# Squares of the step sizes in a selective scan: from GpSimd to ScalarE, behind each head's decay

## The chip, the cores and the metric

One core of a Trainium2 chip runs the whole program in one launch. The metric is the time of the launch on the device in microseconds (us), the median of its runs. The engines are TensorE (PE in the profile, its weight loads PEld), VectorE (DVE), ScalarE (ACT), GpSimd (POOL) and SyncE (SP), each with its own in-order queue; they meet through semaphores only.

## What is computed

A small language-model tower over 8 sequences of 1024 tokens, width 512: an embedding lookup in a table with 64 adapted rows, then a selective scan block, then a feed-forward block on the 128 highest-scored tokens of each sequence. The part around the change is this (cut from the reference; b sequences, l tokens, h = 32 heads, n = 128 states):

```
B_ssm, C_ssm, delta_bias = split(x @ Wx)          # n, n and h columns
gate  = sigmoid(x @ Wg + bg)
delta = softplus(delta_bias[..., :, None] + B_ssm[..., None, :])    # b, l, h, n
hst   = exp(d_t * A) * hst + d_t * d_t            # for each token, per head and state
y     = einsum('blhn,bln->blh', hs, C_ssm)
out   = ((y[..., None] + xg * Dp) .reshape(...) * gate) @ Wo
```

Behind it stand the residual, a layer norm, top-128 routing, gelu(fx @ W1 + b1) @ W2 + b2 on the chosen rows, and a scatter-add. For every head and state there is a step size d_t, its decay exp(d_t * A), and its square d_t * d_t, which is what the scan adds.

## The kernel before

The work is cut by sequence. `one(b, ...)` is a pass that each engine's program has in its own form; the passes -1 to 9 are called one after another (`passes`), and in a pass several sequences are in flight: `pre` makes the projections and gates of sequence b+1, `ssm` scans sequence b, `post` gates, multiplies by Wo and normalises sequence b-1, and `ffn` routes and runs the feed-forward of sequence b-2. Passes 3 to 6 are one hardware loop. Only passes 0 to 7 hold a scan.

Within a pass all engines go through the same 32 steps, one per head h, and what is not the scan is hung on fixed steps: tile t of `pre` starts at step 4 + 3t, tile t of `post` at 6 + 3t, the sixteen weight chunks of the feed-forward at steps 9 to 16 and 18 to 25. That table of steps is the order of the work; every engine's queue follows it, and no engine looks past an instruction that waits.

For the scan, step h of pass b (i = 32 b + h) consists of:

- TensorE, L629: two matmuls spread head h+1's bias over the 128 states, into a ring of three PSUM buffers.
- VectorE, L939: two multiplications by exp_b write `u`, slot h % 4, in halves of 512 tokens. A slot is written again only when decay and square of four heads earlier are done (`s_a`, `s_x`, L934 and L935).
- ScalarE, L535: Ln(1 + u) in place, which makes `u` the step size; it counts `s_d`. A little later in the same step comes `decay(h - 1)`, L478: exp(a_t * u) into `decay`, slot (h - 1) % 2, which waits for the scan of two heads before.
- GpSimd, L399: u * u into `states` (the tensor `x` of the program), which has two groups of four heads; the first head of a group waits until TensorE has contracted the group that lay there before (`s_y`). It counts `s_x`.
- VectorE, L901: `scan(b, h - 2)`, in place over `states`. It waits for the decay (L899) and for the square (L900) of its head.
- TensorE, L641: `contract`, once a group of four heads is scanned, in two halves; VectorE picks the diagonal blocks (L916) and sums them (L921).

The scans of heads 30 and 31 are run at the head of the next pass. Between the passes VectorE writes a flag, and each of ScalarE and VectorE reads it and takes one of two versions of the pass; the data here take the one without `careful`.

GpSimd's other work in a pass: the gathers of the rows of sequence b+1 (L370) and of their adapted versions (L378), xn times dp_row (L411), q_xd plus y (L426), q_gate times q_xd (L430), q_h plus x2 (L434), and the gather and scatter of the feed-forward (L443, L450). VectorE's other long instructions: the subtractions L949 and L956 of the split-precision operands, which wait for the roundings xt_hi (L543) and yt_hi (L550) of ScalarE; xn (L985), the clamp of the gate (L989), x2 (L1007), the logit (L1013), the routing (L842 to L892). ScalarE's other work: copies out of PSUM (L488, L495 to L497, L508, L586), gate (L501, L571, L573), small norm factors (L563, L565, L580, L582), and one Gelu per pass between two table loads (L589, L590).

The few lines that set the decay and the scan:

```
act.activation(a[:, h % ASLOTS, :], u[:, h % USLOTS, :], ACT.Exp, scale=a_t[:, h:h + 1]).then_inc(s_a, 1)
wait(dve, s_a, i + 1)
wait(dve, s_x, i + 1)
dve.tensor_tensor_scan(s, a[:, h % ASLOTS, :], s, 0.0, ALU.mult, ALU.add).then_inc(s_scan, 1)
```

Of the kernel before, what the change touches and what calls it, by code (L numbers as in the profile page):

```python
# [18 lines left out]
ALU = mybir.AluOpType  # L19
ACT = mybir.ActivationFunctionType  # L20
# [4 lines left out]
H, N = 32, 128  # L25
# [11 lines left out]
GROUP = 4  # L37
GROUPS = H // GROUP
BLK = 32
USLOTS, ASLOTS, RING = 4, 2, 3  # L40
# [28 lines left out]
def build(nc, ids, W, delta_t, train_row, train_col, Wx, Wg, bg, Wo, A_t, Dp, Wr, br, W1, b1_t, W2, b2, out):  # L69
# [7 lines left out]
    with ctx:  # L77
        def sb(name, shape, dt=F32):
            return ctx.enter_context(nc.sbuf_tensor(name, shape, dt))

        def sem(name):
            return ctx.enter_context(nc.semaphore(name))
# [29 lines left out]
        u = sb("u", [N, USLOTS, L])  # L112
        a = sb("decay", [N, ASLOTS, L])
        x = sb("states", [N, 2, GROUP, L])
# [49 lines left out]
        s_bc, s_u, s_d, s_a, s_x = sem("bcast_done"), sem("u_ready"), sem("d_ready"), sem("a_ready"), sem("x_ready")  # L164
        s_scan, s_y, s_pick, s_yr, s_yn = sem("scan_done"), sem("contracted"), sem("picked_ready"), sem("y_ready"), sem("y_now_ready")
# [32 lines left out]
        def wait(eng, s, value):  # L198

            if not isinstance(value, int) or value > 0:  # L200
                eng.wait_ge(s, value)
# [142 lines left out]
        def _(pool):  # L344
# [37 lines left out]
            def one(b, pre=False, ssm=False, before=False, post=False, ffn=False):  # L382
# [7 lines left out]
                    pool.tensor_copy(row_now[:, :], row_i[:, col]).then_inc(s_idn, 1)  # L390
                    pool.wait_ge(s_idn, 2 * (b + 1) + 2)
                for h in range(H):
                    if ssm:

                        i = H * b + h
                        wait(pool, s_d, i + 1)
                        if h % GROUP == 0:
                            wait(pool, s_y, 2 * (GROUPS * b + h // GROUP - 1))
                        pool.tensor_tensor(x[:, h // GROUP % 2, h % GROUP, :], u[:, h % USLOTS, :], u[:, h % USLOTS, :],  # L399
                                           ALU.mult).then_inc(s_x, 1)  # L400
                    if pre:
                        for p in range(TILES // 2):
                            if h == gather_step(p):
# [43 lines left out]
                    if ffn and h == chunk_step(CHUNKS - 1) + 3:  # L447
# [4 lines left out]
                            .then_inc(s_sc, 16)  # L452

            passes(pool, one)


        @block.scalar
        def _(act):
# [3 lines left out]
            def one(b, pre=False, ssm=False, before=False, post=False, ffn=False, careful=False):  # L462
# [11 lines left out]
                def decay(h):  # L474
                    i = H * b + h
                    wait(act, s_d, i + 1)
                    wait(act, s_scan, i - 1)
                    act.activation(a[:, h % ASLOTS, :], u[:, h % USLOTS, :], ACT.Exp, scale=a_t[:, h:h + 1]).then_inc(s_a, 1)  # L478

                for h in range(H):  # L480

                    if pre:
# [68 lines left out]
                    if ssm:  # L551
                        if h:
                            decay(h - 1)
                        if h == 5:
                            wait(act, s_y, 2 * GROUPS * b)
                            act.activation(cc[:, :], c_raw[:, :], ACT.Copy).then_inc(s_cc, 1)
# [33 lines left out]
                            act.preload_act_table_set(NATURAL_LOG_EXP)  # L590
                if ssm:
                    decay(H - 1)
                if ssm and not careful:
                    act.sem_inc(s_abs, 2 * H)
                    act.sem_inc(s_l1, H)

            passes(act, either(act, one))


# [483 lines left out]
```

## Time and profile before

| | |
|---|---|
| device time, median of 3 runs | 2286.15 us (2279.81 to 2293.24) |
| span of the profiled execution, first to last instruction | 2283.0 us |
| VectorE busy | 1917.3 us (84%), 2460 instructions |
| TensorE matmul / weight load busy | 1458.4 us (64%) / 1003.8 us (44%) |
| GpSimd busy | 1211.5 us (53%), 707 instructions |
| ScalarE busy | 929.8 us (41%), 1497 instructions |
| mean granted TensorE clock | 0.774 of full speed |

A share of busy time is an average over the whole span: the first 134 us (constants and pass -1) and the last 213 us or so (passes 8 and 9) hold no scan. The page gives no other time for the profiled execution than its span, so sums are made against 2283.0 us. An instruction that started and then could not get on counts as busy, so what the table shows as VectorE's work may hold waiting; this is seen only in the durations of single instructions.

### The profile page before, as it was taken

Reading aid. Unit: us, or ns where it says so; the run is one execution under the profiler, and the core shown is the slowest. Engines: PE = TensorE matmul, PEld = TensorE weight load, DVE = VectorE, ACT = ScalarE, POOL = GpSimd, SP = SyncE. Lnnn points to the kernel's source line nnn. Section 1 sums busy time; section 2 is a strip of 40 time slices with the busy share of each in tenths; the row PEclk is TensorE's granted clock in tenths of the full one; section 3 lists DMA queues with packets and bytes.
Section 4 is the critical chain, followed back from the end, with each engine's and each line's share of the span. In section 5 each row is a group of like instructions: output and inputs, shape, how many; then the busy total and the mean of one; then the engine's idle time right before and its main releaser. Section 6 shows DMA issues by size and latency. Waiting matters only on the chain.

```text
span 2283.0 us, 28433 instructions
## 1 busy us (share of the span) xinstructions
PE 1458.4 (64%) x9186; PEld 1003.8 (44%) x9186; DVE 1917.3 (84%) x2460; ACT 929.8 (41%) x1497; POOL 1211.5 (53%) x707
## 2 busy tenths in 40 slices
PE   2746646774588628883488627883488636764735
PEld 1634424552375416651375415652366414533523
DVE  6159988998999988997999979997999989996250
ACT  0344544453355424643255424643256423530201
POOL 3245656675467536764477536763467525661210
PEclk9868867796699758995599757995599856875968
DMA  3211102232145212541145212442235311522624
GB/s 115 85 42 61 47 24 93 83 107 70 61 136 183 84 60 84 183 136 57 61 139 176 80 61 81 167 150 62 69 125 169 95 47 57 165 78 79 216 79 133
DMA packets 140705, 228.36 MB, mean 100 GB/s; under 512 B 18240, under 2 KB 51520, under 8 KB 140516
## 3 DMA queue, kind: packets, MB, share of 16 engines
q1 hardware_dynamic: 128436, 205.02, 27.1%
q0 software_dynamic: 12080, 21.15, 4.0%
q8 instruction: 79, 1.29, 0.2%
q14 instruction: 110, 0.90, 0.1%
HBM read 156.74 MB, written 86.11 MB: 106 GB/s over the span
## 4 chain that ended last, share of the span: by engine, by line
DVE 44%; issue 28%; PE 10%; POOL 9%; DMA 5%; ACT 3%; DVEq 1%; SPq 0%; POOLq 0%; ACTq 0%
DVE states L901 15%; DVE u L939 8%; POOL states L399 3%; DVE gate L989 3%; DVE x L1007 3%; PE ps_t L614 2%; DVE picked L916 2%; POOL q_xd L426 2%; DVE xn L985 2%; DVE stats L999 1%; DVE one_hot L861 1%; POOL emb L378 1%; DMA q_xd<-skip 1%; DVE q_h L997 1%; PE ps_p L614 1%
## 5 line engine op out<-in xcount | busy, mean ns | idle before, releaser
L399 POOL TENSOR_TENSOR states<-u 128x1024 f32<-128x1024 f32 x256 | 612.1, 2392 | 699.6 <-ACT u L535 672.7
L901 DVE TENSOR_TENSOR_SCAN states<-decay,states 128x1024 f32<-128x1024 f32 x256 | 705.8, 2757 | 69.1 <-issue 56.0
L629 PE MATMUL ps_e<-exp_db,head_sel 64*128 64x512 f32 x512 | 257.1, 558 | 467.9 <-DVE u L939 345.6
L535 ACT ACTIVATE u<-u 128x1024 f32<-128x1024 f32 x256 | 270.7, 1057 | 488.1 <-DVE u L939 486.8
L629 PEld LDWEIGHTS ps_e<-exp_db,head_sel 64*128 64x128 f32 x512 | 101.8, 223 | 609.1 <-DVE u L939 418.0
L939 DVE TENSOR_TENSOR u<-ps_e,exp_b 128x512 f32<-128x512 f32 x512 | 327.5, 681 | 20.1 <-PE ps_e L629 19.0
L478 ACT ACTIVATE decay<-u,a_t 128x1024 f32<-128x1024 f32 x256 | 292.1, 1141 | 12.9 <-DVE states L901 12.9
L641 PE MATMUL ps_y<-states,c_now 128*32 128x128 f32 x4096 | 183.0, 335 | 29.8 <-DVE picked L916 29.4
L641 PEld LDWEIGHTS ps_y<-states,c_now 128*32 128x32 f32 x4096 | 135.1, 133 | 80.8 <-issue 60.6
L426 POOL TENSOR_TENSOR q_xd<-q_xd,y_now 128x512 f32<-128x512 f32 x64 | 105.2, 1643 | 94.9 <-DMA q_xd<-skip 93.5
L740 PE MATMUL ps_f<-fxt,ffn_w 128*128 128x128 f32 x1024 | 131.6, 284 | 23.3 <-DMA ffn_w<-W 17.7
L747 PE MATMUL ps_f<-ffn_w,hid 128*128 128x512 f32 x256 | 129.8, 633 | 19.2 <-DMA ffn_w<-W 11.8
L740 PEld LDWEIGHTS ps_f<-fxt,ffn_w 128*128 128x128 f32 x1024 | 124.8, 198 | 31.8 <-DMA ffn_w<-W 18.8
L614 PE MATMUL ps_t<-wg_hi,xt_hi 128*128 128x512 f32 x256 | 125.7, 491 | 0.0
L411 POOL TENSOR_TENSOR xn<-xn,dp_row 128x512 f32<-128x512 f32 x64 | 96.1, 1501 | 42.4 <-PE ps_t L662 41.9
L614 PE MATMUL ps_t<-wg_hi,xt_lo 128*128 128x512 f32 x256 | 115.9, 453 | 0.0
L614 PE MATMUL ps_b<-wo_hi,yt_hi 128*128 128x512 f32 x256 | 112.1, 438 | 5.6 <-DVE yt_lo L956 5.6
L614 PE MATMUL ps_t<-wg_lo,xt_hi 128*128 128x512 f32 x256 | 114.3, 447 | 0.0
L378 POOL DMA_INDIRECT emb<-adapted,row_now x64 | 87.0, 1359 | 47.6 <-DMA emb<-W,id_now 34.1
L614 PE MATMUL ps_p<-wx_hi,xt_hi 128*128 128x320 f32 x256 | 98.8, 386 | 19.4 <-DVE xt_lo L949 18.3
L430 POOL TENSOR_TENSOR q_gate<-q_gate,q_xd 128x512 f32<-128x512 f32 x64 | 98.9, 1545 | 10.9 <-DMA q_gate<-gates 2.3
L614 PE MATMUL ps_b<-wo_hi,yt_lo 128*128 128x512 f32 x256 | 103.7, 405 | 0.0
(166 smaller groups left out, 2875.3 us busy)
## 6 DMA issues: line engine op xcount, KB each, us to landing
ffn_w<-W SPq DMA_DIRECT2D x128, 512.0 KB, 4.3
embedded<-emb SPq DMA_DIRECT2D x64, 256.0 KB, 2.5
skip<-xn SPq DMA_DIRECT2D x64, 256.0 KB, 3.7
gates<-gate SPq DMA_DIRECT2D x64, 256.0 KB, 4.0
q_xd<-skip SPq DMA_DIRECT2D x64, 256.0 KB, 3.8
q_gate<-gates SPq DMA_DIRECT2D x64, 256.0 KB, 4.1
q_h<-embedded SPq DMA_DIRECT2D x64, 256.0 KB, 2.9
normed<-x SPq DMA_DIRECT2D x64, 256.0 KB, 3.6
```

The costliest lines, as they stand in the source:

```text
L378: pool.indirect_dma_start(emb[:, t % 4, :], None, adapted_dram, bass.IndirectOffsetOnAxis(row_now[:, t:t + 1], 0), bounds_check=TRAIN - 1, ...
L399: pool.tensor_tensor(x[:, h // GROUP % 2, h % GROUP, :], u[:, h % USLOTS, :], u[:, h % USLOTS, :], ALU.mult).then_inc(s_x, 1)
L426: pool.tensor_tensor(g, g, y_now[:, t, :].unsqueeze(2).broadcast_to([P, H, HD]), ALU.add).then_inc(s_ym, 1)
L478: act.activation(a[:, h % ASLOTS, :], u[:, h % USLOTS, :], ACT.Exp, scale=a_t[:, h:h + 1]).then_inc(s_a, 1)
L535: act.activation(u[:, h % USLOTS, :], u[:, h % USLOTS, :], ACT.Ln, bias=1.0).then_inc(s_d, 1)
L614: last = pe.matmul(psum, lhs[:, k, :], rhs[:, k, :], start=(k == 0 and j == 0), stop=(k == KC - 1 and j == 2 and not more))
L629: pe.matmul(ps_e[:, k % RING, :], head_sel[:, h:h + 1].broadcast_to([2 * H, P]), edb[:, DM * half:DM * half + DM], start=True, stop=True). ...
L641: last = pe.matmul(ps_y[BLK * q:BLK * q + BLK, P * j:P * j + P], cc[:, BLK * k:BLK * k + BLK], x[:, g % 2, :, BLK * k:BLK * k + BLK], star ...
L740: last = pe.matmul(ps_f[:, col:col + P], w[:, k, P * f:P * f + P], fxt[:, k, :], start=(k == 0), stop=(k == KC - 1))
L747: last = pe.matmul(ps_f[:, :], hid[:, f, :], w[:, j, :], start=(f == 0), stop=(f == FT - 1))
L901: dve.tensor_tensor_scan(s, a[:, h % ASLOTS, :], s, 0.0, ALU.mult, ALU.add).then_inc(s_scan, 1)
L939: dve.tensor_tensor(u[:, h % USLOTS, cols], ps_e[:, (2 * h + half) % RING, :], eb[:, cols], ALU.add if careful else ALU.mult).then_inc(s_u, 1)
```

## The change

GpSimd no longer computes u * u. ScalarE does it with its Square function, in a new helper `square(h)`, called straight behind `decay(h)`, with the same two waits (the step size `s_d`, and for the first head of a group the contraction `s_y`) and the same count `s_x`.

```diff
                 for h in range(H):
-                    if ssm:
-
-                        i = H * b + h
-                        wait(pool, s_d, i + 1)
-                        if h % GROUP == 0:
-                            wait(pool, s_y, 2 * (GROUPS * b + h // GROUP - 1))
-                        pool.tensor_tensor(x[:, h // GROUP % 2, h % GROUP, :], u[:, h % USLOTS, :], u[:, h % USLOTS, :],
-                                           ALU.mult).then_inc(s_x, 1)
                     if pre:
...
                     act.activation(a[:, h % ASLOTS, :], u[:, h % USLOTS, :], ACT.Exp, scale=a_t[:, h:h + 1]).then_inc(s_a, 1)
+
+                def square(h):
+                    i = H * b + h
+                    wait(act, s_d, i + 1)
+                    if h % GROUP == 0:
+                        wait(act, s_y, 2 * (GROUPS * b + h // GROUP - 1))
+                    act.activation(x[:, h // GROUP % 2, h % GROUP, :], u[:, h % USLOTS, :], ACT.Square).then_inc(s_x, 1)
...
                         if h:
                             decay(h - 1)
+                            square(h - 1)
...
                 if ssm:
                     decay(H - 1)
+                    square(H - 1)
```

ScalarE's queue in a pass with all parts, one step in which a tile of `post` is rounded. Before:

```order
L535 ACTIVATE u<-u 128x1024 [waits u_ready]
L550 ACTIVATE yt_hi<-ps_b 128x512 [waits wo_done,post_t]
L478 ACTIVATE decay<-u,a_t 128x1024 [waits scan_done,d_ready]
L571 ACTIVATE gate<-gate 128x512 [waits gate_min]
L573 ACTIVATE gate<-gate 128x512 [waits gate_ln]
L580 ACTIVATE rstd<-mv,small 128x1 [waits mv2_ready]
L582 ACTIVATE rstd<-rstd 128x1 [waits lnv2_ready]
```

The same stretch of ScalarE's queue with the change (its lines are numbered 1 or 8 lower):

```order
L534 ACTIVATE u<-u 128x1024 [waits u_ready]
L549 ACTIVATE yt_hi<-ps_b 128x512 [waits wo_done,post_t]
L470 ACTIVATE decay<-u,a_t 128x1024 [waits scan_done,d_ready]
L477 ACTIVATE states<-u 128x1024 [waits d_ready]
L571 ACTIVATE gate<-gate 128x512 [waits gate_min]
L573 ACTIVATE gate<-gate 128x512 [waits gate_ln]
L580 ACTIVATE rstd<-mv,small 128x1 [waits mv2_ready]
L582 ACTIVATE rstd<-rstd 128x1 [waits lnv2_ready]
```

One instruction (L477) stands between the decay and what followed it; nothing else moved. Both programs have 17 table loads in ScalarE's queue, at the same places.

GpSimd's queue in such a pass, some steps in the first third. Before:

```order
L411 TENSOR_TENSOR xn<-xn,dp_row 128x512 [waits pre_t]
L399 TENSOR_TENSOR states<-u 128x1024 [waits d_ready] x2
L370 DMA emb<-W,id_now 128x512 [waits xn_ready,rows_spilled_even]
L370 DMA emb<-W,id_now 128x512
L426 TENSOR_TENSOR q_xd<-q_xd,y_now 128x512 [waits y_now_ready,post_load_xg]
L430 TENSOR_TENSOR q_gate<-q_gate,q_xd 128x512 [waits y_gated,post_load_even]
L399 TENSOR_TENSOR states<-u 128x1024 [waits d_ready]
L378 DMA emb<-adapted,row_now 128x512 [waits rows_even]
```

The same with the change:

```order
L403 TENSOR_TENSOR xn<-xn,dp_row 128x512 [waits pre_t]
L370 DMA emb<-W,id_now 128x512 [waits xn_ready,rows_spilled_even]
L370 DMA emb<-W,id_now 128x512
L418 TENSOR_TENSOR q_xd<-q_xd,y_now 128x512 [waits y_now_ready,post_load_xg]
L422 TENSOR_TENSOR q_gate<-q_gate,q_xd 128x512 [waits y_gated,post_load_even]
L378 DMA emb<-adapted,row_now 128x512 [waits rows_even]
```

The squares are gone and with them the wait for the step size that tied GpSimd to ScalarE head by head; the gathers, and the sums and products of the other sequences, stand in the same order with their own waits.

## Rows read from the trace of the kernel before

**Rows 1.** Page, part 1: busy us (share of the span) xinstructions of each engine.
```profile
PE 1458.4 (64%) x9186; PEld 1003.8 (44%) x9186; DVE 1917.3 (84%) x2460; ACT 929.8 (41%) x1497; POOL 1211.5 (53%) x707
```
**Rows 2.** Windows, one per pass: stretch us, PE, PEld, DVE, ACT, POOL busy, PEclk, DMA share, GB/s.
```profile
807.40:1067.60 260.20, 175.78 (x1148) 121.90 (x1148) 237.92 (x302) 115.75 (x187) 151.13 (x87) 0.78 0.34 108
1067.60:1326.90 259.30, 175.33 (x1148) 121.90 (x1148) 237.72 (x303) 115.74 (x187) 149.93 (x87) 0.78 0.34 108
```
**Rows 3.** Waits of VectorE: us in total, times, longest us.
```profile
DVE xt_lo L949 <- ACT xt_hi L543: 58.8, 14, 10.3
...
DVE states L901 <- issue: 56.0, 7, 11.7
DVE yt_lo L956 <- ACT yt_hi L550: 38.0, 16, 7.2
DVE q_h L997 <- PE ps_b L614: 23.0, 7, 5.8
DVE u L939 <- PE ps_e L629: 19.0, 17, 1.8
...
DVE states L901 <- ACT decay L478: 11.2, 27, 1.0
...
DVE states L901 <- POOL states L399: 1.6, 1, 1.6
```
**Rows 4.** Lines, VectorE and GpSimd: shapes xcount | busy us, mean ns | idle before, releasers.
```profile
L901 DVE TENSOR_TENSOR_SCAN states<-decay,states 128x1024 f32<-128x1024 f32 x256 | 705.8, 2757 | 69.1 <-issue 56.0 <-ACT decay L478 11.2 <-POOL states L399 1.6
L399 POOL TENSOR_TENSOR states<-u 128x1024 f32<-128x1024 f32 x256 | 612.1, 2392 | 699.6 <-ACT u L535 672.7 <-issue 26.3
```
**Rows 5.** Timeline of VectorE and GpSimd, 1213 to 1226 us: start us, us, line, tiles.
```profile
1213.03 2.28 DVE L901 TENSOR_TENSOR_SCAN states<-decay,states 128x1024 f32<-128x1024 f32 x1
...
1218.78 3.90 DVE L901 TENSOR_TENSOR_SCAN states<-decay,states 128x1024 f32<-128x1024 f32 x1
...
1218.65 1.88 POOL L399 TENSOR_TENSOR states<-u 128x1024 f32<-128x1024 f32 x1
```
**Rows 6.** Timeline of VectorE: first and last scan stretched behind a square (59 in all).
```profile
200.45 3.42 DVE L901 TENSOR_TENSOR_SCAN states<-decay,states 128x1024 f32<-128x1024 f32 x1
...
2051.08 3.97 DVE L901 TENSOR_TENSOR_SCAN states<-decay,states 128x1024 f32<-128x1024 f32 x1
```
**Rows 7.** Lines, VectorE's clamp of the gate and x2, mean over all.
```profile
L989 DVE TENSOR_SCALAR gate<-gate 128x512 f32<-128x512 f32 x64 | 89.5, 1399 | 6.6 <-ACT gate L501 6.6
...
L1007 DVE TENSOR_SCALAR x<-q_h,mv,rstd 128x512 f32<-128x512 f32 x64 | 75.7, 1182 | 0.6 <-ACT rstd L582 0.6
```
**Rows 8.** Timeline of VectorE: one of each while GpSimd runs nothing.
```profile
125.43 0.43 DVE L989 TENSOR_SCALAR gate<-gate 128x512 f32<-128x512 f32 x1 [6.60 <-ACT gate L501]
...
1155.72 0.52 DVE L1007 TENSOR_SCALAR x<-q_h,mv,rstd 128x512 f32<-128x512 f32 x1
```
**Rows 9.** Lines, ScalarE: Ln and decay.
```profile
L535 ACT ACTIVATE u<-u 128x1024 f32<-128x1024 f32 x256 | 270.7, 1057 | 488.1 <-DVE u L939 486.8 <-issue 0.7
L478 ACT ACTIVATE decay<-u,a_t 128x1024 f32<-128x1024 f32 x256 | 292.1, 1141 | 12.9 <-DVE states L901 12.9
```
**Rows 10.** Timeline of ScalarE and VectorE around 1133 us: a scan released by its decay.
```profile
1132.08 1.14 ACT L478 ACTIVATE decay<-u,a_t 128x1024 f32<-128x1024 f32 x1
...
1133.25 2.29 DVE L901 TENSOR_TENSOR_SCAN states<-decay,states 128x1024 f32<-128x1024 f32 x1 [0.34 <-ACT decay L478]
```
**Rows 11.** Lines, GpSimd's other instructions on 128x512.
```profile
L426 POOL TENSOR_TENSOR q_xd<-q_xd,y_now 128x512 f32<-128x512 f32 x64 | 105.2, 1643 | 94.9 <-DMA q_xd<-skip 93.5 <-POOL y_now L416 0.6
L430 POOL TENSOR_TENSOR q_gate<-q_gate,q_xd 128x512 f32<-128x512 f32 x64 | 98.9, 1545 | 10.9 <-DMA q_gate<-gates 2.3 <-POOL q_xd L426 0.4
L411 POOL TENSOR_TENSOR xn<-xn,dp_row 128x512 f32<-128x512 f32 x64 | 96.1, 1501 | 42.4 <-PE ps_t L662 41.9
L434 POOL TENSOR_TENSOR q_h<-q_h,x 128x512 f32<-128x512 f32 x64 | 93.9, 1468 | 14.2 <-DVE x L1007 14.2
```
**Rows 12.** Timeline of ScalarE: a table load.
```profile
693.35 1.28 ACT L589 ACT_TABLE_LOAD   x1
```

## Prediction

> **What bounds the kernel.** I read the page's busy times first [rows 1]: no engine is full over the span, VectorE comes nearest with 84%. The share by pass is more telling: in the windows of two passes of the hardware loop [rows 2] VectorE is busy 238 of 260 us, TensorE 175, GpSimd 150, ScalarE 116. So a steady pass is VectorE's, with some 22 us of gaps. What are they? In the waits of VectorE [rows 3] the largest that recurs is "issue" in front of a scan, 7 times, 56.0 us in all: the start of a new pass, which this change leaves alone. Then come waits for products and roundings of TensorE and ScalarE (58.8, 38.0, 23.0 and 19.0 us). For a square it waited once, 1.6 us, for a decay 27 times, 11.2 us in all. By the waits alone, then, taking the squares from GpSimd would bring next to nothing.
>
> The durations tell another story. The scan takes 2757 ns in the mean [rows 4], but 2.28 us when nothing disturbs it [rows 5]. In the same rows a scan that starts at 1218.78, 0.13 us after a square of GpSimd began, takes 3.90 us. The square lasts 1.88 us and ends at 1220.53; 2.28 us more is 1222.81, and the scan ends at 1222.68. So it stood still, "busy", until GpSimd was done. The clamp of the gate and x2 do the same: 1399 and 1182 ns in the mean [rows 7] against 0.43 and 0.52 us while GpSimd runs nothing [rows 8]. GpSimd pays too: its square takes 1.88 us alone and 2392 ns in the mean [rows 4, 5].
>
> **The change, part by part.**
>
> *VectorE's standing still, removed.* The sizes over the span: scan 256 x (2757 - 2280) ns = 122 us; clamp 64 x (1399 - 430) = 62 us; x2 64 x (1182 - 520) = 42 us [rows 4, 5, 7, 8]. I went through VectorE's whole timeline and set each instruction that was over its undisturbed time beside the GpSimd instruction that was running when it started. Counting xn, the logit and the routing as well, 248 instructions lose 294 us, and 159 of them, with 189 us, stand behind a square: 59 scans (first and last in [rows 6], 72 us), 43 of x2 (42 us), 22 clamps (33 us), 22 of xn (24 us), 13 others (18 us). Check by another way: squares are 612 of GpSimd's 1211.5 busy us [rows 1, 4], 51%, and 51% of 294 is 150 us. I take **-189 us**, since the count looks at the very instructions, and keep 150 as the other end.
>
> *ScalarE's 256 new instructions.* The trace has no Square. The nearest row is Ln on the same 128x1024 tile, 1057 ns; the decay with its scale from memory takes 1141 ns [rows 9]. I take 1.06 us: 271 us in all, 34 per pass, so ScalarE goes to 150 of some 240 us. That fits; it waits 486.8 us for `u` alone [rows 9]. What lands on the path is the scan's wait. The scan of a head runs when its decay is done, and now the square, 1.06 us later, must be done too. 27 scans already wait for their decay [rows 3], like the one in [rows 10], and would wait the full 1.06: 29 us. In the timeline 44 scans start within 1.1 us of the end of their decay, nearly all at steps 0 and 5 to 10 of a pass, where ScalarE is held up by products of TensorE; filling each to 1.1 us gives **+40 us**. The upper end: of the 256 decays, 120 are followed by ScalarE's next instruction less than 1.1 us after their end, and if each of these passed its delay on, 120 x 1.06 = 127 us. The lower end is 29.
>
> *What follows in ScalarE's queue* (gate, the norm factors, copies out of PSUM) comes up to 1.06 us later. A norm factor for x2 is used a step later, and a step has at least a scan of 2.28 us, which covers it: 0. Where two instructions of ScalarE gate VectorE, at xt_hi and yt_hi, they stand ahead of the decay in their step and wait for TensorE.
>
> *TensorE comes closer.* A pass shorter by some 24 us leaves TensorE's 175 us in about 240. Its waits for roundings and of VectorE for its products are 58.8 + 38.0 + 23.0 + 19.0 = 139 us over the span now [rows 3]; the xt_lo part has only 14 waits, up to 10.3 us, and most of those belong to pass -1, which has no squares. Between 0 and 60 us come on top; I take **+25**, as the steps 7 to 17, a third of a pass, leave TensorE little idle.
>
> *GpSimd's other instructions* keep stopping VectorE: 294 - 189 = 105 us now. They are 4 x 64 sums and products of 105.2, 98.9, 96.1 and 93.9 us [rows 11], besides gathers. No longer queued behind squares, they start earlier and may hit more or less often: -20 to +40, I take **+12**. What GpSimd issues otherwise, gathers and the scatter, comes no later than before; its wait for the step size is gone. SyncE's queue is the same.
>
> *The new wait inside ScalarE.* At the first head of each group it waits for a contraction. GpSimd made the same wait a step earlier and its trace shows no time lost on TensorE there: 0.
>
> Sum: -189 + 40 + 25 + 12 = -112 us, to a span of 2283.0 - 112 = 2171. The median of the runs is 3.15 us above that span, so I forecast 2174 us.
>
> *A rule that speaks against it.* The table loads in the trace take 1.28 us [rows 12] and there are 17 in either program, so Square is taken to run with the tables that Ln and Exp already use. The Trainium skill, page "ScalarE: Activation LUTs", section "Table sets: the hidden batching unit", names relu, copy, identity and abs as what every set holds, and not Square, and the same page puts a switch at about 2.66 us; by that, two switches per head would add an estimated 512 x 2.66 = 1362 us and the sum would be a slowdown to some 3500 us. No run here shows a switch for Square.
>
> **The rivals.**
>
> *A: half is given back.* Steps 5 to 12 of a pass turn on TensorE and ScalarE, not on VectorE. Of the 189 us, 38 fall there; if they bring nothing, ScalarE's delay is 84 us, midway between 40 and 127, and TensorE takes 40, the sum is -151 + 84 + 40 + 12 = -15; with milder values of each it lies anywhere from -75 to -12. For it: ScalarE and TensorE lie close together there, and one delay feeds the other. Against: in steps 13 to 31 VectorE has next to no waits, and most of the gain is there. Result 2211 to 2274, with -75 to -34 likelier.
>
> *B: the stops only change their cause.* If each of the 256 other instructions stopped VectorE for its whole 1.26 us of undisturbed length, that would be 323 us in place of the some 98 they cost now: +225, and with -189 + 40 the change does nothing that was meant: near 2286, no measurable change (less than 0.5%, 11 us, which is about what a measurement of this kernel can tell). For it: the mechanism is the same for every GpSimd instruction. Against: they depend on VectorE and DMA, not on a free GpSimd. By the Trainium skill, page "SBUF — State Buffer", section "Who interferes with whom", whoever issues first gets the shared ports for the whole instruction; that is how the stopped scan above reads, and it makes rival B possible.
>
> *C: ScalarE becomes the bound, slower.* If ScalarE's chain Ln, decay, square were what a step waits for, all 271 us would land on it: 271 - 189 = +82, about 2368 us. It decides once the squares delay a head by more than 189 / 256 = 0.74 us in the mean. For it: ScalarE runs ahead of nothing at steps 7 to 12, where it has no idle time before Ln. Against: three instructions make 1.06 + 1.14 + 1.06 = 3.26 us, less than u (1.28) and scan (2.28), the least a step costs VectorE, and the mean step is 260 / 32 = 8.1 us. A table switch that the order does not show would be 512 x 1.28 = 655 us by [rows 12]; I give it 0.01.
>
> *D: more gain than 165 us*, when ScalarE's delay and TensorE's both vanish: down to 2097.
>
> **How the numbers follow.** Forecast (2121 to 2211) 0.64; A 0.16; B, no change, 0.08; C with the table switch 0.08; D 0.04. The range must hold 0.8: the forecast, of A the part down to a gain of 34 us (0.13), and of D what reaches to a gain of 171 (0.03), so 2115 to 2252. Faster by over 0.5%: 0.64 + 0.16 + 0.04 = 0.84; within: 0.08; slower: 0.08.
>
> **What would show it.** Right: scans near 2.45 us in the mean, clamp and x2 well under 1 us, no VectorE instruction stretched except behind GpSimd's lines L403 to L426 (its sums and products, renumbered); GpSimd at about 600 us busy, ScalarE at 1200; Square near 1.06 us; VectorE's busy time down by about 180, its waits up by 60 or so, mostly scans on the square at steps 5 to 10 and at the start of a pass. Wrong: scans that wait for squares in the rest of the pass, which is C; a clamp as slow as before, which is B; more than 17 table loads.

## The result, and the profile after

| | before | with the change |
|---|---|---|
| device time, median (range) | 2286.02 us (2279.81 to 2293.24) | 2089.19 us (2081.30 to 2094.64) |
| ratio, 95% interval | | 0.9138 (0.9107 to 0.9169) |
| span of the profiled execution | 2283.0 us | 2092.2 us |
| VectorE busy / the rest of the span | 1917.3 / 365.7 us | 1715.3 / 376.9 us |

The change takes 197 us off, 8.6%. The forecast was 2174 us, a gain of 112, in a range that ended at 2115. The sign and what pays, VectorE's stops behind the squares, were right; the size was not. The measured time lies below the range and even below my rival D's 2097.

The page of the changed kernel, part 1, against [rows 1]: busy us (share of the span) xinstructions.

```profile
PE 1420.3 (68%) x9186; PEld 982.8 (47%) x9186; DVE 1715.3 (82%) x2460; ACT 1160.4 (55%) x1753; POOL 583.8 (28%) x451
```

VectorE runs the same 2460 instructions in 202 us less of busy time. GpSimd loses 628 us, more than its 612 us of squares, and ScalarE gains 231, less than the 268 of its new line, since its instructions overlap a little where they follow each other closely. The windows of two passes of the hardware loop, against [rows 2] (a pass goes from one exp_db of VectorE to the next):

```profile
960.50:1196.60 236.10, 169.94 (x1148) 118.53 (x1148) 211.12 (x303) 144.65 (x219) 74.03 (x56) 0.79 0.38 119
1196.60:1431.10 234.50, 168.99 (x1148) 118.03 (x1148) 211.19 (x302) 144.60 (x219) 73.79 (x55) 0.79 0.39 119
```

The passes are some 235 us long now, against 260. ScalarE is at 145 us, near the 150 forecast. TensorE is at 169 to 170 us for the same 1148 matmuls, where it had 175 to 176; its mean granted clock is 0.79, where it was 0.78. VectorE's waits, against [rows 3] (us in total, times, longest):

```profile
DVE states L902 <- issue: 60.5, 7, 12.1
...
DVE xt_lo L950 <- ACT xt_hi L542: 55.3, 8, 10.3
DVE states L902 <- ACT states L477: 41.4, 38, 2.0
DVE yt_lo L957 <- ACT yt_hi L549: 31.0, 12, 7.9
DVE q_h L998 <- PE ps_b L615: 22.0, 7, 4.7
DVE u L940 <- PE ps_e L630: 12.0, 9, 1.8
```

The scans now wait 38 times for the square, 41.4 us; the 11.2 us for the decay and the 1.6 for a square of GpSimd are gone, so 29 us of it are new. The waits that hang on TensorE, for which I had added 25 us, fell instead: 58.8 + 38.0 + 23.0 + 19.0 = 139 us before, 55.3 + 31.0 + 22.0 + 12.0 = 120 now. The lines of the instructions that had been stopped, against [rows 4, 7] and, for L477, [rows 9]: shapes xcount | busy us, mean ns | idle before.

```profile
L902 DVE TENSOR_TENSOR_SCAN states<-decay,states 128x1024 f32<-128x1024 f32 x256 | 606.5, 2370 | 103.0 <-issue 60.5 <-ACT states L477 41.4
...
L477 ACT ACTIVATE states<-u 128x1024 f32<-128x1024 f32 x256 | 268.1, 1047 | 0.0
...
L1014 DVE CUSTOM_DVE_ANT_0 one_hot<-x,wr_row,small 128x512 f32<-128x512 f32 x64 | 87.3, 1365 | 2.3
...
L1008 DVE TENSOR_SCALAR x<-q_h,mv,rstd 128x512 f32<-128x512 f32 x64 | 43.2, 674 | 0.6 <-ACT rstd L582 0.6
...
L990 DVE TENSOR_SCALAR gate<-gate 128x512 f32<-128x512 f32 x64 | 37.4, 585 | 6.6 <-ACT gate L500 6.6
```

The scan is at 2370 ns in the mean, 90 above its undisturbed 2.28 us, where it had been 477 above. The clamp fell from 1399 to 585 ns, x2 from 1182 to 674. Of the long instructions only the logit (L1014) rose, from 1100 to 1365. Counted over the whole timeline as in the prediction, VectorE is still stopped for 93 us, where it was 294. Square takes 1047 ns and never waits.

So at first sight there is 201 us less of standing still, and 11 us more of everything else. Two things are hidden in that: why the stops fell by more than the squares' own 189, and why 29 us of new waits for ScalarE show only as 11 in the sum.

### The profile page after: what moved, and what is told of

Its sections match the earlier page's. It is cut to its first block, busy times and chain, and to the rows that moved or that the text cites. A ratio compares the mean times of both kernels' runs of the same rounds, so it can differ in the third digit from the quotient of the medians.

```text
span 2092.2 us, 28304 instructions
## 1 busy us (share of the span) xinstructions
PE 1420.3 (68%) x9186; PEld 982.8 (47%) x9186; DVE 1715.3 (82%) x2460; ACT 1160.4 (55%) x1753; POOL 583.8 (28%) x451
## 4 chain that ended last, share of the span: by engine, by line
DVE 40%; PE 25%; issue 23%; ACT 8%; DMA 2%; DVEq 1%; POOL 1%; ACTq 0%; POOLq 0%; SPq 0%
DVE states L902 13%; DVE u L940 7%; PE ps_t L615 6%; PE ps_y L642 3%; DVE picked L917 2%; PE ps_p L615 2%; ACT decay L470 2%; ACT states L477 2%; PE ps_e L630 2%; PE ps_b L615 2%; PE ps_f L748 2%; PE ps_f L741 2%; DVE one_hot L862 2%; DVE stats L1000 1%; DVE one_hot L859 1%
## 5 line engine op out<-in xcount | busy, mean ns | idle before, releaser
L902 DVE TENSOR_TENSOR_SCAN states<-decay,states 128x1024 f32<-128x1024 f32 x256 | 606.5, 2370 | 103.0 <-issue 60.5
L630 PE MATMUL ps_e<-exp_db,head_sel 64*128 64x512 f32 x512 | 250.4, 548 | 380.8 <-DVE u L940 262.6
L940 DVE TENSOR_TENSOR u<-ps_e,exp_b 128x512 f32<-128x512 f32 x512 | 327.3, 680 | 13.5 <-PE ps_e L630 12.0
L477 ACT ACTIVATE states<-u 128x1024 f32<-128x1024 f32 x256 | 268.1, 1047 | 0.0
L418 POOL TENSOR_TENSOR q_xd<-q_xd,y_now 128x512 f32<-128x512 f32 x64 | 78.6, 1228 | 493.5 <-DMA q_xd<-skip 492.0
L426 POOL TENSOR_TENSOR q_h<-q_h,x 128x512 f32<-128x512 f32 x64 | 103.9, 1624 | 180.9 <-DVE x L1008 180.9
L615 PE MATMUL ps_t<-wg_hi,xt_hi 128*128 128x512 f32 x256 | 117.8, 460 | 0.0
L378 POOL DMA_INDIRECT emb<-adapted,row_now x64 | 82.6, 1291 | 114.1 <-DMA emb<-W,id_now 100.3
L615 PE MATMUL ps_t<-wg_hi,xt_lo 128*128 128x512 f32 x256 | 109.5, 428 | 0.0
L615 PE MATMUL ps_t<-wg_lo,xt_hi 128*128 128x512 f32 x256 | 108.8, 425 | 0.0
```

The lines of the kernel that those rows point to most:

```text
L426: pool.tensor_tensor(q_h[:, t % 2, :], q_h[:, t % 2, :], x2[:, t % 2, :], ALU.add).then_inc(s_base, 1)
L477: act.activation(x[:, h // GROUP % 2, h % GROUP, :], u[:, h % USLOTS, :], ACT.Square).then_inc(s_x, 1)
L615: last = pe.matmul(psum, lhs[:, k, :], rhs[:, k, :], start=(k == 0 and j == 0), stop=(k == KC - 1 and j == 2 and not more))
L630: pe.matmul(ps_e[:, k % RING, :], head_sel[:, h:h + 1].broadcast_to([2 * H, P]), edb[:, DM * half:DM * half + DM], start=True, stop=True). ...
L940: dve.tensor_tensor(u[:, h % USLOTS, cols], ps_e[:, (2 * h + half) % RING, :], eb[:, cols], ALU.add if careful else ALU.mult).then_inc(s_u, 1)
```

## The experiments

Each kernel was timed against the kernel before on the same chip. That kernel's median there was 2287.8 to 2289.4 us, where it was 2286.0 beside the changed kernel, so differences of a few us between runs are not read. Each ratio is known to about 0.003, 6 or 7 us, so a difference between two runs is known to about 10 us; taken from the ratios, the 34, 23 and 27 us read below for GpSimd's waits, the logit and the square ahead would be 30, 28 and 31. Edits are against the changed kernel; "stopped" is the time of VectorE above its undisturbed durations, counted over each trace as in the prediction.

| run | median us | ratio to before (95%) | stopped, us |
|---|---|---|---|
| the change | 2089.2 | 0.914 (0.911 to 0.917) | 93 |
| no squares at all | 2055.2 | 0.899 (0.896 to 0.901) | 97 |
| GpSimd waits for each head | 2123.7 | 0.927 (0.924 to 0.930) | 118 |
| squares on both engines | 2304.4 | 1.007 (1.004 to 1.009) | 288 |
| squares twice on ScalarE | 2152.7 | 0.940 (0.938 to 0.943) | 97 |
| even heads on GpSimd | 2195.1 | 0.959 (0.956 to 0.961) | 203 |
| sum behind the logit | 2065.9 | 0.902 (0.898 to 0.905) | 71 |
| square one head ahead | 2062.6 | 0.900 (0.898 to 0.903) | 97 |
| both of these | 2036.6 | 0.889 (0.887 to 0.891) | 80 |
| no squares, GpSimd waits | 2096.6 | 0.916 (0.913 to 0.918) | 133 |
| GpSimd's other work cut | 2019.7 | 0.884 (0.881 to 0.887) | 0.3 |

### No squares at all

```diff
-                    act.activation(x[:, h // GROUP % 2, h % GROUP, :], u[:, h % USLOTS, :], ACT.Square).then_inc(s_x, 1)
+                    act.sem_inc(s_x, 1)
...
                         wait(dve, s_x, i - USLOTS + 1)
+                        wait(dve, s_scan, i - USLOTS + 1)
...
-                    dve.tensor_tensor_scan(s, a[:, h % ASLOTS, :], s, 0.0, ALU.mult, ALU.add).then_inc(s_scan, 1)
+                    dve.tensor_tensor_scan(s, a[:, h % ASLOTS, :], u[:, h % USLOTS, :], 0.0, ALU.mult, ALU.add).then_inc(s_scan, 1)
```

> No square is made by anyone: ScalarE only counts s_x at the square's place, and the scan adds the step size u instead of its square (the output is not the reference's), so that scan, waits for s_y and all other work stay. Theory 'slack' (the 268 us of squares fill idle time of ScalarE, and the 41 us that scans wait for a square stand in place of other waits): within 15 us of the changed kernel, 2075 to 2095 us. Theory 'path' (my forecast's +40 for ScalarE is there and hidden in the sum by some other gain): 2045 to 2060 us. Either way no scan waits for a square.

2055.2 us, 34 below the changed kernel. So ScalarE's squares do cost 34 us of time: theory "path". My +40 was nearly right: without squares the scans wait 7.1 us for ScalarE (for the decay), against 41.4. The small growth of VectorE's waits had hidden it, because other waits went away at the same time. 268 us of work cost 34, an eighth.

### GpSimd waits for each head

```diff
                 for h in range(H):
+                    if ssm:
+                        wait(pool, s_d, H * b + h + 1)
                     if pre:
```

> The changed kernel, with GpSimd again waiting for every head's step size (s_d) at the place of the old square, but doing no work there. Theory 'ports' (the gain is VectorE no longer stopped by the squares): 2080 to 2100 us, stretched time of VectorE near 93 us as in the changed kernel. Theory 'queue' (a good part of the gain is GpSimd's other instructions coming earlier once its queue is not tied to the heads, with yt_hi's and xt_hi's waits shorter): 2110 us or more, and the waits of yt_lo back near 38 us.

2123.7 us, 34 above the changed kernel: theory "queue". GpSimd does nothing more than before, it only may not run ahead of the heads. This gain I had not put in the sum at all. But how does a wait on GpSimd cost time? The lines of this run say it, against the fence above:

```profile
L904 DVE TENSOR_TENSOR_SCAN states<-decay,states 128x1024 f32<-128x1024 f32 x256 | 616.9, 2410 | 95.4 <-issue 50.0 <-ACT states L479 45.2
...
L992 DVE TENSOR_SCALAR gate<-gate 128x512 f32<-128x512 f32 x64 | 68.6, 1072 | 8.1 <-ACT gate L502 8.1
L1016 DVE CUSTOM_DVE_ANT_0 one_hot<-x,wr_row,small 128x512 f32<-128x512 f32 x64 | 65.3, 1021 | 2.3
...
L890 DVE TENSOR_SCALAR slot_rhs<-weigh,small 128x8 f32<-128x8 f32 x8 | 9.9, 1235 | 0.3
```

Tied to the heads, GpSimd's products start just ahead of the clamp of the gate (24 of the 43 stopped clamps stand behind the product xn times dp_row), and it takes 1072 ns, against 585 when the queue is free: 31 us. The scan and xn lose 10 and 5 more, and a short instruction of the routing (L890) 8, since five of its eight take 1.83 us in place of 0.23, while the logit wins 22. VectorE's busy time is 1740.1 against 1715.3 us; the waits of yt_lo are 35.1 against 31.0 us, those for ps_e 18.6 against 12.0. So most of it (25 of the 29 us by which the two spans differ) is again VectorE standing still (118 us of stops against 93), by a rearrangement of who meets whom, and theory "queue" and theory "ports" are for the most part one mechanism here.

### Squares on both engines

GpSimd's squares count on a semaphore of their own, s_xp, and ScalarE's waits for it.

```diff
+                    if ssm:
+                        wait(pool, s_d, H * b + h + 1)
+                        if h % GROUP == 0:
+                            wait(pool, s_y, 2 * (GROUPS * b + h // GROUP - 1))
+                        pool.tensor_tensor(x[:, h // GROUP % 2, h % GROUP, :], u[:, h % USLOTS, :], u[:, h % USLOTS, :],
+                                           ALU.mult).then_inc(s_xp, 1)
...
+                    wait(act, s_xp, i + 1)
                     act.activation(x[:, h // GROUP % 2, h % GROUP, :], u[:, h % USLOTS, :], ACT.Square).then_inc(s_x, 1)
```

> Both engines make every square: GpSimd at its old place, ScalarE behind the decay, waiting for GpSimd's count, and overwriting the same values. Theory 'ports': VectorE is stopped as before, scan mean back near 2750 ns, and the time is that of the kernel before plus ScalarE's own cost, 2270 to 2320 us. If the gain came otherwise (ScalarE's place giving a better rhythm of the waits), the time stays under 2200 us.

2304.4 us, 0.7% above the kernel before. With ScalarE's square in place, GpSimd's square and its waits take back the whole gain and more; VectorE's busy time is 1909.8 us again. The scans:

```profile
L910 DVE TENSOR_TENSOR_SCAN states<-decay,states 128x1024 f32<-128x1024 f32 x256 | 686.9, 2684 | 101.3 <-issue 51.6 <-ACT states L485 48.9
```

2684 ns, near the 2757 of before. The gain is GpSimd's work leaving, and nothing in ScalarE's rhythm. ScalarE's own price over the kernel before is 15 us here, less than the 34 of the first run; that ScalarE's lateness is partly covered where VectorE is stopped anyway is likely, and no run tried it by itself.

### Squares twice on ScalarE

```diff
+                    act.activation(x[:, h // GROUP % 2, h % GROUP, :], u[:, h % USLOTS, :], ACT.Square).then_inc(s_dum, 1)
+                    wait(act, s_dum, i + 1)
                     act.activation(x[:, h // GROUP % 2, h % GROUP, :], u[:, h % USLOTS, :], ACT.Square).then_inc(s_x, 1)
```

> ScalarE makes every square twice, the second behind the first with a wait: some 280 us more work on ScalarE, 1440 of 2090 us. Theory 'slack': there is still idle time of ScalarE in steps 13 to 31, so the cost is small in those and at most 1.2 us per head at steps 5 to 10, 10 to 60 us. Theory 'path' (each microsecond of ScalarE per head costs what the forecast said, 0.15 us per us and rising): 60 to 120 us. ScalarE as the bound would be 200 or more.

2152.7 us: +64 for the second square, after +34 for the first. That is at the lower edge of "path" (60) and so close to the upper edge of "slack" (also 60) that this run by itself does not tell them apart; the first run does. ScalarE is busy 1422.6 of 2154 us, and the scans wait for it 72 times, 96.0 us:

```profile
DVE states L905 <- ACT states L480: 96.0, 72, 5.6
```

The price rises with each microsecond of ScalarE, but at 66% busy it is still far from the bound; rival C's 0.74 us per head is not reached even with a doubled square ((34 + 64) / 256 = 0.38).

### Even heads on GpSimd, odd heads on ScalarE

```diff
-                    if ssm:
+                    if ssm and h % 2 == 0:
...
-                    wait(dve, s_x, i + 1)
+                    wait(dve, s_x if h % 2 else s_xp, H // 2 * c + h // 2 + 1)
```

(GpSimd's square as in the run on both engines, counted by s_xp, with the first line its condition; ScalarE leaves the even heads out; VectorE's wait for a slot of u likewise.)

> Even heads' squares on GpSimd as before, odd heads' on ScalarE as in the change, each with its own count. Theory 'ports': VectorE is stopped behind squares about half as long, 80 to 100 us of the former 189, and with half of ScalarE's 34 us and a queue of GpSimd tied to every second head the time is in the middle, 2175 to 2215 us. Theory 'GpSimd has room for some': if every second square finds a gap where VectorE needs no port, stops behind squares fall below 60 us and the time is 2120 to 2150 us.

2195.1 us, 106 above the changed kernel and 94 below the one before. VectorE is stopped behind the remaining squares 70 times for 70 us, so 0.55 us for each of the 128, where it was 0.74 for each of the 256. That is less than the 80 to 100 us expected and more than the 60 of the other theory; but GpSimd's other instructions and gathers stop it 133 us instead of 93 or 105. The time is that of "ports": half of the squares cost about half, and GpSimd had no free place for them at the heads tried.

### No squares, and GpSimd waits for each head

The edits of the first two runs together.

> As the run without squares (nobody makes them, the scan adds u; the output is not the reference's), but GpSimd waits for every head's step size at the place of its old square. It closes the sum: set against the kernel before it has the same queue of GpSimd and differs by the 256 squares alone. If ports, queue and ScalarE's cost add up, the queue costs here what it cost in the changed kernel (34 us), so 2080 to 2100 us, and the squares' stops are the 190 to 205 us that remain to the kernel before. If the queue's 34 us came only together with ScalarE's squares, the time is that of the run without squares, 2055 to 2065 us.

2096.6 us. But for the scan's other operand, this kernel differs from the one before by the 256 squares alone, with GpSimd's queue released at nearly the same points. So the squares on GpSimd are worth 2287.8 - 2096.6 = 191 us. That is all that leaves with them, and not their stops alone. By the two profiled executions, VectorE's busy time falls by 161 us (1917.3 to 1755.9): the 189 us of stops behind squares go, but VectorE is stopped 133 us behind GpSimd's other work here, against 105 before. The rest of the span falls by 22 us (365.7 to 343.7), 12 of them in front of the first scans of a pass:

```profile
DVE states L904 <- issue: 43.9, 7, 9.3
```

So the count of 189 names the stops rightly; that the time came out within 2 us of it is in part chance. The free queue is worth 2096.6 - 2055.2 = 41 us here and 34 in the changed kernel. With the squares gone, the others do hit more often, as forecast with +12, as long as the queue is tied. The clamp is stopped as in the run where GpSimd waits for each head (1085 ns in the mean).

### GpSimd's other sums and products cut short

```diff
-                                pool.tensor_tensor(xn[:, t % 2, :], xn[:, t % 2, :], dp_row[:, :], ALU.mult).then_inc(s_xd, 1)
+                                pool.tensor_tensor(xn[:, t % 2, 0:8], xn[:, t % 2, 0:8], dp_row[:, 0:8], ALU.mult).then_inc(s_xd, 1)
```

(and q_xd, q_gate and q_h cut to 8 columns in the same way)

> The changed kernel with GpSimd's four other sums and products per tile (xn with dp_row, q_xd with y, q_gate with q_xd, q_h with x2) cut to 8 columns each; the rest of each is left out (the output is not the reference's). Theory 'ports': of the 93 us that VectorE is still stopped, all but the gathers' 9 go, so stretched time under 20 us; the time falls by 75 to 110 us, to 1980 to 2015. Rival 'already covered' (the remaining stops fill waits that would be there anyway, above all for TensorE at steps 5 to 12): the stretched time goes but the waits grow, and the time falls by less than 50 us.

2019.7 us, 70 below the changed kernel: between the two theories. The stops are gone down to 0.3 us, those behind the gathers too, though the gathers were left as they are. VectorE's busy time falls by 91 us (1715.3 to 1624.3), and its waits grow by 14, of which 12 are scans waiting for the square:

```profile
DVE states L901 <- ACT states L476: 53.5, 55, 2.0
```

So of each microsecond of stop that is removed now, three quarters come out as time. With the squares, 161 us less of busy time had come with 191 us less of time.

### Two edits that use this

The logit rose because x2, when it is done, releases both the logit on VectorE and GpSimd's sum of q_h and x2, and both want their two inputs. In the timeline of the changed kernel (start us, us):

```profile
1162.24 1.89 DVE L1014 CUSTOM_DVE_ANT_0 one_hot<-x,wr_row,small 128x512 f32<-128x512 f32 x1
1162.30 1.29 POOL L426 TENSOR_TENSOR q_h<-q_h,x 128x512 f32<-128x512 f32 x1 [3.36 <-DVE x L1008]
```

The logit, 0.75 us when undisturbed, ends 0.54 us after the sum does. The edit lets the sum wait for the logit:

```diff
-                                wait(pool, s_x2, n + 1)
+                                wait(pool, s_lg, n + 1)
                                 pool.tensor_tensor(q_h[:, t % 2, :], q_h[:, t % 2, :], x2[:, t % 2, :], ALU.add).then_inc(s_base, 1)
```

> The changed kernel with one wait altered: GpSimd's sum q_h plus x2 waits for the logit (s_lg), not for x2, so that it cannot stand in front of VectorE's logit instruction, and then meets the two products into u, which have one input in SBUF. Theory 'ports, who comes first': logit instructions fall from 1365 ns to under 1100 ns in the mean, stops behind that sum from 36 us to under 15, and the time falls by 15 to 35 us. Rival 'the stop only moves': another instruction of VectorE is stopped instead, stretched time stays near 93 us, time within 8 us of the changed kernel.

2065.9 us, 23 less, for one altered wait. In its timeline:

```profile
1145.78 0.75 DVE L1014 CUSTOM_DVE_ANT_0 one_hot<-x,wr_row,small 128x512 f32<-128x512 f32 x1
1146.63 1.28 POOL L426 TENSOR_TENSOR q_h<-q_h,x 128x512 f32<-128x512 f32 x1 [4.16 <-DVE logit L1014]
```

The logit is down to 974 ns in the mean. All stops fall from 93 to 71 us; those behind this sum fall from 36 to about 15. They did not only move.

The other edit turns to ScalarE's 34 us. The scan of head h-2 waits for the square of h-2, which is made behind its decay though its input was ready a step before:

```diff
                             decay(h - 1)
-                            square(h - 1)
+                        square(h)
...
                     decay(H - 1)
-                    square(H - 1)
```

> ScalarE makes the square of head h, not of h-1, behind the decay of h-1: the same work, the square a step earlier, with no square left at the end of a pass. Theory 'latency' (ScalarE's cost of 34 us is scans that wait for the square behind their own decay): waits of the scan for ScalarE fall from 41 us to 10 to 15 us, and the time falls by 15 to 30 us. Rival 'throughput' (at steps 5 to 12 ScalarE is late by its whole work, whatever its order): waits change their name from square to decay and the time stays within 8 us. A loss would mean that ScalarE now waits for a contraction at the first head of a group.

2062.6 us, 27 less, theory "latency". ScalarE does the same work in the same time; no scan waits for a square any more, and for the decay:

```profile
DVE states L901 <- ACT decay L470: 9.6, 20, 1.8
```

Against the run without squares (2055.2 us), what ScalarE's 268 us of squares cost is now 7 us, too little to be told from nothing.

> Both edits together. If both theories hold, their gains add: 30 to 60 us under the changed kernel, 2030 to 2060 us; if only one holds, the time is that one's.

2036.6 us: 53 below the changed kernel, near the 23 + 27 = 50 of the two alone, and 11% below the kernel before, still with all its work done. This is the best full version of the study.

## Why the prediction missed

**The reading of what bounds the kernel was right.** The waits alone had spoken against any gain; the durations spoke for one, and the run on both engines shows that it was they. All the stops behind squares went, and with GpSimd's queue as before the 256 squares are worth 191 us of time, against the term of -189 (an agreement that is partly chance, as said there). My check by GpSimd's share of busy time, which had given 150, was the poorer one. One row I misread: of VectorE's waits that recur, the largest is not "issue", 56.0 us, but xt_lo, 58.8 us in 14 waits.

Set against the two profiled executions, whose spans differ by 191 us, the four terms read:

| term | forecast | measured by VectorE's stops and waits |
|---|---|---|
| stops behind squares | -189 | -189 |
| stops behind GpSimd's other instructions | +12 | -12 (105 to 93) |
| scans waiting for decay or square | +40 | +29 (12.8 to 41.4) |
| waits that hang on TensorE | +25 | -19 (139 to 120) |

The misses are 24, 11 and 44 us, together the 79 by which the gain was forecast too small; the rest of VectorE's time changed by 1 us in sum. Two steps failed, and they are told below.

**ScalarE's 256 instructions.** Square was forecast at 1.06 us and took 1047 ns; the term of +40 measures +34 in time. Of the 38 waits for a square, 12 with 10.6 us were for heads 17 to 27, where I had expected few. Steps 5 to 12, where rival A saw half the gain lost, gave no such loss: from the start of head 3's scan (step 5) to that of head 11's (step 13), summed over the passes, the time fell from 452 to 384 us, a third of the gain.

**GpSimd's other instructions is one step that failed.** I took +12, and wrote that "no longer queued behind squares, they start earlier and may hit more or less often", -20 to +40. With the queue tied, that is what is measured: their stops are 118 us with ScalarE's squares and 133 without, against 105, so +13 and +28. What the term left out is the freed queue: it takes the stops down to 93 and is worth 34 to 41 us of time. Both halves of that were open to a look at the timeline: the clamp was stopped 55 times of 64, and 33 of those stops stood behind other instructions than squares. I priced the freed queue by how long each instruction runs, not by where its release would put it.

**TensorE comes closer**, +25, is the other step that failed, and by this sum the larger: its waits fell by 19 us, from 139 to 120. My argument took TensorE's busy time per pass as fixed (175 us in 240) and expected what remains to be exposed. It was 169 to 170 us in 235 instead. Part of the fall belongs to the freed queue: in the run with the squares on ScalarE and GpSimd tied, those waits are 54.9 + 35.1 + 22.2 + 18.6 = 131 us, and TensorE's own wait for q_gate is 8.6 us there, 3.4 in the changed kernel and 15.0 before. The other 8 of the 19 us are not traced to a cause. That VectorE, no longer stopped, hands xn and x2 to TensorE sooner is likely; the granted clock, 0.774 over the span before and 0.786 after, with 38 us less of busy matmul time, may have its part. Neither was tried by itself.

By the medians of the runs, taking the squares away with the queue tied gives -191, freeing the queue -41, and ScalarE's squares +34. These three steps lead from the kernel before to the changed one, so that they add up to its 2089.2 us (2287.8 - 191 - 41 + 34 = 2090) is no proof of them; what they show is the size of each. In another order they differ: with the queue tied ScalarE's squares cost 27 us (2123.7 - 2096.6), and freeing it then gives 34. The range failed with these two steps: it had let the gain grow at most to 171 us, as if removing a stop could only be worth that stop, less what it exposes.

**The rivals.** B, that the stops only change their cause, happened in small at the logit (+17 us) and was outweighed at the clamp. B's own numbers did not fit what it forecast: -189 + 40 + 225 is +76 us, a slowdown, and not "near 2286". C had no part: its sign, waits for squares in the rest of the pass, showed in 12 small waits, but ScalarE's squares cost 34 / 256 = 0.13 us per head, far from 0.74. Its table switch did not occur: the trace has 17 table loads in both kernels, 1.28 us each, and a Square of 1047 ns between Ln and Exp with no load near it. The Trainium skill, page "ScalarE: Activation LUTs", section "Table sets: the hidden batching unit", does not name Square among what every set holds; here Square ran with the tables of Ln and Exp in place and no switch beside it, so the slowdown worked out by that list did not come about.

## What to carry to other kernels

Compare the mean duration of each instruction with its shortest: an instruction that stands still counts as busy, so neither busy shares nor waits show that another engine is in its way, and here that was 294 of 2283 us. Where VectorE is the bound, GpSimd's sums and products are paid for on VectorE too (here 0.74 us for each square); put such work on ScalarE where that has room, a step ahead of its use, and release what must stay on GpSimd behind the VectorE instruction that would be hit. When a step leaves an in-order queue, price where the rest of that queue will land, not only the step.

## What the runs showed of the hardware that I had not expected

Which VectorE instructions are stopped. The scan, the clamp, x2, xn and the logit are; the products into u (L940), with one input in PSUM, keep 680 ns in the mean in every run, 681 before. The Trainium skill, page "SBUF — State Buffer", section "Who interferes with whom", says that a VectorE instruction with at most one input in SBUF, outside its two-port modes, does not contend with GpSimd; the u products agree, and the altered wait of one run made 23 us out of it. The clamp and x2 also have one tile as input and are stopped; by that page they would have to run in a two-port mode, and no row here names an instruction's mode.

An instruction that began 0.06 us ahead of GpSimd's was the one that stood still (the logit at 1162.24, the sum at 1162.30). By the records' starts alone one would have expected the reverse; the recorded start does not tell which of the two goes first.

The gathers do not stop VectorE. The count put 9 us of the changed kernel behind them, since they were running when three scans started; but GpSimd's product and sum follow at once, and the scan ends 2.15 us after the sum, which is nearly its whole undisturbed length:

```profile
1322.40 5.21 DVE L902 TENSOR_TENSOR_SCAN states<-decay,states 128x1024 f32<-128x1024 f32 x1
...
1321.88 1.01 POOL L378 DMA_INDIRECT emb<-adapted,row_now  x1 [0.30 <-issue]
1322.92 1.30 POOL L403 TENSOR_TENSOR xn<-xn,dp_row 128x512 f32<-128x512 f32 x1
1324.18 1.28 POOL L426 TENSOR_TENSOR q_h<-q_h,x 128x512 f32<-128x512 f32 x1
```

The 51 scans of the traces before and after that meet nothing but gathers take 2.27 to 2.35 us, and with GpSimd's sums and products cut short these three stops were gone too. Here the scan's record starts 0.52 us ahead of the product's, and still the scan stood still.
